# A graph layer and slice attention on one core: eight 64-column multiplies in place of one 512-column multiply

**Profiler page.** The page is one execution under the profiler, slowest core; times in us unless marked ns, Lnnn a source line. Parts: engine busy times, 40 slices in busy tenths (PEclk is TensorE's granted clock), DMA queues, the critical chain, the costliest instruction groups (busy, mean ns, idle before and its releaser), DMA issues. The chain is left out here.

```text
span 2479.8 us, 50370 instructions
## 1 busy us (share of the span) xinstructions
PE 2258.5 (91%) x13280; PEld 1955.5 (79%) x13280; DVE 1334.3 (54%) x4774; ACT 684.2 (28%) x2396; POOL 1671.1 (67%) x1797
## 2 busy tenths in 40 slices
PE   1578999999999999999999999999999999998999
PEld 0367888888888888888888888888888888886888
DVE  6645555655555555555555555555555655552322
ACT  6502332322323332232323323222323332212000
POOL 0077777777777777777777777777777777770550
PEclk9979999999999999999999999999999999999999
DMA  8643444444444444444444444444444444442992
GB/s 274 222 141 115 137 137 137 137 137 137 130 137 136 137 137 137 138 137 132 134 137 138 136 137 136 137 138 132 133 137 138 138 136 137 136 130 75 358 365 77
DMA packets 166731, 370.77 MB, mean 150 GB/s; under 512 B 38072, under 2 KB 83655, under 8 KB 166408
## 3 DMA queue, kind: packets, MB, share of 16 engines
q0 software_dynamic: 79968, 218.47, 30.8%
q1 hardware_dynamic: 72328, 135.72, 15.8%
q10 hardware_dynamic: 14112, 12.85, 1.5%
HBM read 302.67 MB, written 64.23 MB: 148 GB/s over the span
## 5 line engine op out<-in xcount | busy, mean ns | idle before, releaser
L1174 POOL DMA_INDIRECT a_rows<-table,a_idx x1649 | 1579.5, 958 | 502.3 <-issue 418.9
L1347 PEld LDWEIGHTS ap_chunk<-a_spot,a_rows 128*128 128x128 f32 x6664 | 877.8, 194 | 247.2 <-issue 107.6
L1347 PE MATMUL ap_chunk<-a_spot,a_rows 128*128 128x96 f32 x6664 | 912.2, 278 | 132.1 <-DMA a_rows<-table,a_idx 98.6
L1271 DVE TENSOR_TENSOR acc<-acc,ap_chunk 128x192 f32 x1666 | 584.8, 351 | 798.2 <-PE ap_chunk L1347 681.5
L1363 PE MATMUL ap_acc<-w_sb,acc 128*128 128x257 f32 x3136 | 762.9, 386 | 0.0
L1363 PEld LDWEIGHTS ap_acc<-w_sb,acc 128*128 128x128 f32 x3136 | 569.5, 192 | 67.0
L1252 DVE TENSOR_SCALAR a_spot<-a_count,keys 128x96 f32<-128x96 f32 x1666 | 346.1, 282 | 2.2 <-issue 1.6
L820 ACT ACTIVATE s_ex<-sp_lg,s_least 128x64 f32<-128x64 f32 x776 | 231.1, 324 | 346.5 <-DVE s_least L776 346.5
L804 ACT ACTIVATE s_xT<-sp_x 128x256 f32<-128x256 f32 x98 | 37.6, 383 | 721.3 <-PE sp_x L864 721.3
L886 PE MATMUL sp_tok<-s_xn,s_sw 128*128 128x256 f32 x784 | 190.9, 387 | 2.1 <-DVE s_sw L792 2.1
L1200 ACT ACTIVATE acc<-acc 128x2048 f32<-128x2048 f32 x91 | 173.9, 1912 | 38.1 <-DVE s_deg L747 35.6
(11 more groups left out here) (167 smaller groups left out, 1145.1 us busy)
## 6 DMA issues: line engine op xcount, KB each, us to landing
mid<-s_sx SPq DMA_DIRECT2D x98, 384.0 KB, 2.9
o_sl<-mid SPq DMA_DIRECT2D x98, 384.0 KB, 14.2
a_rows<-table,a_idx POOLq DMA_INDIRECT x1666, 2.8
p_x<-in_x SPq DMA_DIRECT2D x14, 896.0 KB, 7.3
table<-p_hn SPq DMA_DIRECT2D x14, 896.0 KB, 6.3
s_bs<-in_x SPq DMA_DIRECT2D x98, 128.0 KB, 3.4
s_hrow<-table SPq DMA_DIRECT2D x98, 128.0 KB, 4.1
out<-o_ot ACTq DMA_DIRECT2D x98, 128.0 KB, 5.3
```

Source lines behind the costliest of these rows:

```text
L1174: pool.indirect_dma_start(out=rows[:, c, :], out_offset=None, in_=table, in_offset=bass.IndirectOffsetOnAxis(ap=idx[:, k, c:c + 1], axis=0 ...
L1271: nc.vector.tensor_tensor(a, a, part.rearrange("p (a l) -> p a l", l=LOC), ALU.add).then_inc(added, 1)
L1347: e = nc.tensor.matmul(p_chunk[:, pair % BANKS, at:at + KEYS], rows[:, c, h * P:(h + 1) * P], spot[:, c, :], start=True, stop=True)
```

**Old kernel.**

| quantity | value |
|---|---|
| time, median of 3 runs | 2481.69 us (2479.55 to 2484.1) |
| profiled execution, its own time | 2481.9 us |
| profiled execution, span | 2479.8 us |
| TensorE (PE) matmul busy | 2258.5 us, 91% |
| GpSimd (POOL) busy | 1671.1 us, 67% |
| VectorE (DVE) busy | 1334.3 us, 54%, 4774 instructions |
| ScalarE (ACT) busy | 684.2 us, 28% |
| granted TensorE clock, mean | 0.99 of full speed |

**Task.**

```python
def gnn(h, weight, sl_w, sl_b, edge_index, edge_type, n):
    src, dst = edge_index
    hW = jnp.einsum('nd,rde->rne', h, weight)
    m = segment_sum(hW[edge_type, src], dst, n)
    deg = jnp.maximum(segment_sum(ones, dst, n), 1.0)[:, None]
    return h @ sl_w.T + sl_b + m / deg

def ffn(x, ...):                                   # H = 8 heads, G = 64 slices
    slice_weights = softmax((x_mid @ W_slice + b_slice) / temp, axis=-1)
    slice_norm = slice_weights.sum(axis=2)
    slice_token = einsum('bhnc,bhng->bhgc', fx_mid, slice_weights) / (slice_norm + 1e-5)
    ...                                            # attention among the slice tokens
    out_x = einsum('bhgc,bhng->bhnc', out_slice, slice_weights)
    return out_x @ W_out + b_out

x = x + gnn(layernorm(x), ...)
x = x + ffn(layernorm(x), ...)
```

**Modification.** The product of the exponentials (128 x 512) and the reciprocals (128 x 8, each repeated over 64 columns) was one two-source instruction. It becomes eight instructions with one source tensor of 64 columns each, and the head's reciprocal as a scalar per partition. The semaphore is incremented by the last of them. All 98 tiles do this.

```diff
@@ -789,7 +789,10 @@ tile_dve, step S_SW
             if not general and isinstance(t, int) and t == TILES - 1:
                 dve.wait_ge(real_ok, 3)
-            nc.vector.tensor_tensor(heads(sw[:, :]), heads(softmax_in(t, general)[2]), per_head(inv[:, 0, :]), ALU.mult).then_inc(sw_ok, 1)
+            from_ex = softmax_in(t, general)[2]
+            for h in range(H):
+                e = nc.vector.tensor_scalar(sw[:, h * G:(h + 1) * G], from_ex[:, h * G:(h + 1) * G], inv[:, 0, h:h + 1], None, ALU.mult)
+            e.then_inc(sw_ok, 1)
```

**Effect.** The kernel needs nearly the same time, 0.45% less.

The kernel became faster. The median of six runs is 2469.16 us (2468.78 to 2472.0), against 2480.62 us (2478.41 to 2484.1) for six runs of the kernel before beside it. The ratio is 0.9955, with a 95% interval of 0.9945 to 0.9965, so 11.5 us went away. The profiled execution took 2468.78 us, with a span of 2466.9 us.

A forecast was written before the change was run, and what follows sets the result against it. The prediction took GpSimd's issue of gathers as the bound, with added VectorE time nearly all absorbed; 2481.7 us plus 1.2 us for the last tiles gave 2482.9 us, forecast as 2483 us, between 2478 and 2491 us.

The forecast's parts named there:

- GpSimd's gathers set the pace: Where the change acts, GpSimd's issue of gathers was said to set the pace: 17 gathers make a tile of 21.5 us.
- A gather takes a fixed time: In the 1300 us read, 1031 gathers on GpSimd were said to take 1301 us, 1.262 us each including the fixed gap.
- Eight steps cost 0.58 us more a tile: On VectorE, eight steps were put at 1.27 us against one instruction of 0.684 us, 57 us more over 98 tiles.
- The price of 0.94 ns a column: VectorE's cost per column, from 149 ns between one-scalar and two-scalar forms over 159 columns; used to price the 64-column steps.
- The added VectorE time is absorbed: Hardly any added VectorE time was put on the path: VectorE idled 0.82 us before the second add after the step.
- The last tiles pay two steps: In the last tiles, ahead of the token stage, about two steps of 0.58 us were estimated to add 1.2 us.
- The strongest way to another result: Late adds behind the step hold TensorE and the gathers: a third of tiles, 19 us, 2501 us; slower had chance 0.14.

**Why the prediction was wrong.**

The main cause of the measured outcome: the single multiply of the kernel before, 683 ns with two sources in SBUF, held GpSimd's gathers at their beginning in almost half of the tiles, 44 of them for 15.4 us in all, and the gathers set the pace. Eight one-source steps hardly hold them, 13 gathers for 0.3 us. Gathers of over 1.15 us went from 47 to 2, the gathers' busy time from 1579.5 to 1564.3 us, and the time from 2480.62 to 2469.16 us. That it is the multiply's use of SBUF, and not its length or VectorE's timing, was shown by moving one of its sources to PSUM: the instruction still took 680 ns, no gather waited for it, gathers of over 1.15 us fell to 2, and the kernel took 2465.52 us, 15.5 us less than the kernel before.

Point by point:

- *GpSimd's gathers set the pace.* Right. Their idle time is 502.3 or 502.4 us in all six kernels, the fixed gap alone, so the stage is as long as their busy time says.
- *A gather takes a fixed time, 1301 us over 1031 of them, 1.262 us each.* This is the step that failed. The mean of 958 ns was taken for a constant, while the median is 946 ns and the longest was 1485 ns: the 12 ns between mean and median, times 1649, are about the 20 us that the gathers lost to other work, 15.4 of them to this multiply. The rest went mainly to other VectorE steps. The prediction then priced the removed instruction as 0.684 us of VectorE's time only, and not by what it did to the engine that set the pace.
- *Eight steps cost 0.58 us more a tile, 57 us in all.* The mechanism was right and the size a little low. They followed each other at 0.163 us in place of 0.145 and took about 1.39 us; in sum 137.2 us in place of 66.2, and VectorE's busy time rose by 74 us. The price of 0.94 ns a column, taken from two different forms, was too high: a one-source multiply took 488 ns with 512 columns and 273 with 64, 0.48 ns a column, and by that the 0.175 us between one-hot builds of 96 columns gives 0.16 us for 64.
- *The added VectorE time is absorbed.* Right. The idle time of VectorE before its adds fell from 798.2 to 701.3 us, and no gather waited for it.
- *The last tiles pay two steps, 1.2 us.* Right in kind, low in size: from the start of the last gather to the end of the span it took 249.5 us before and 251.7 us after. All of the last four tiles have 0.7 us more there. It is part of why 15.1 us of earlier gathers became 12.9 us of the span and 11.5 us of the median.
- *The strongest way to another result was a slower kernel through late adds, 2501 us.* It did not come about, as no gather waited for a late add, and it was on the wrong side; a faster kernel (by over 0.2%) got a chance of 0.04 and no mechanism.

The Trainium skill, "SBUF — State Buffer", section "Who interferes with whom", says that a VectorE instruction with two SBUF inputs contends with a GpSimd instruction that reads SBUF, and that a `tensor_scalar` can contend as well, in the modes in which it uses both ports; the one that starts second waits for the other. The trace agrees where the multiply started first: the gather, which reads its row numbers from SBUF, was held by the two-source multiply, and by the one-source multiply of 512 columns (1.17 us), and no longer by the two-source one once one of its sources lay in PSUM. Where the gather started first the trace agrees only in part: the two-source multiply took 0.69 to 0.73 us in place of 0.68 where it began together with a gather, but in the 41 tiles in which a gather was already under way it took its 0.68 us as if alone. The same section infers that `tensor_tensor` leaves the writing of a gather's descriptors alone; for these gathers the measurement decides, and it says that they were held, up to 0.54 us each.

**What stays open.**

With the multiply cut into eight pieces that kept both sources in SBUF the kernel took 2475.86 us, about half of the gain. Those pieces, at a distance of 0.135 us, kept a gather out until the eighth was done if they began over half a microsecond ahead of it, and not if they began 0.27 us ahead; the eight one-source steps, at 0.163 us, let it in and waited themselves. This was seen in the timelines and not explained. No run told the distance of the pieces apart from the count of their sources. Nor does a run show which part of a gather waits.

**What to carry to other kernels.**

Where GpSimd issues gathers back to back and they set the pace, read the spread of their durations, not the mean alone: here median against mean, times the count, gave the 20 us that was lost to waits which no idle time showed. Then see which VectorE instruction runs where the long ones begin; give it a source in PSUM, if the data are there anyway, or cut it into short one-source steps, even at the price of more VectorE time, as long as VectorE is not the limit. An instruction's cost is not only its own time on its own engine.

**What was not expected of the hardware.**

- A gather issued by GpSimd waits if it begins 0.02 to 0.27 us behind a 0.68 us multiply of two tensors in SBUF on VectorE. All 44 such gathers ended 0.82 us after that instruction: 1.22 to 1.49 us in place of 0.946.
- A one-source multiply of 128x512 within SBUF took 488 ns, one of 128x64 took 273 ns: 215 ns for 448 columns, 0.48 ns a column. The two-source one took 683 ns.
- The adds of 128x192 with one source in PSUM, 351 ns and 1666 of them, lengthened no gather that the trace shows, while three of the 13 of the same size with both sources in SBUF lengthened one by 0.11 to 0.31 us.
- One-source steps within SBUF hold gathers for a short time too: 85 gathers of the kernel before, of 0.96 to 1.04 us, ended 0.82 us after a one-hot build of 96 columns, and lost 3.4 us in all.
- With one source VectorE can be the one that waits: where a gather began 0.57 to 0.74 us into the eight steps, the burst took 1.56 to 1.71 us in place of 1.39. The single one-source multiply took up to 0.70 us in place of 0.48 where it began 0.50 to 0.71 us after a gather.
